# Identity products in three waits of TensorE, around the last two groups of an attention block

### Which function is being tuned?

```python
kv = jnp.concatenate([context, latents], axis=1)
q = (latents @ Wq).reshape(bsz, q_len, HEADS, HEAD_DIM).transpose(0, 2, 1, 3)
k = (kv @ Wk).reshape(bsz, kv_len, KV_HEADS, HEAD_DIM).transpose(0, 2, 1, 3)
v = (kv @ Wv).reshape(bsz, kv_len, KV_HEADS, HEAD_DIM).transpose(0, 2, 1, 3)
q = rms_norm(q, q_norm_w)
k = rms_norm(k, k_norm_w)
...
scores = jnp.einsum('bhgqd,bhkd->bhgqk', qg, k) * scale
probs = jax.nn.softmax(scores.astype(jnp.float32), axis=-1).astype(q.dtype)
out = jnp.einsum('bhgqk,bhkd->bhgqd', probs, v)
...
return out @ Wo
...
x = x + _L0_xattn_ref(_layernorm(x, axis=-1), ctx_4096, ...)
x = x + _L0_attn_ref(_layernorm(x, axis=-1), ...)
x = x + _L0_ffn_ref(_layernorm(x, axis=-1), ...)
```

### What does the change do?

`keep_clock` can write to a bank that its caller names. It is called in three more places: 8 identity products ahead of the row sums of group 6 (behind a wait for the last of the key sums, since bank 3 held keys and values), 5 ahead of the transposes of the last group's maxima, and 9 ahead of the row sums of group 7. Their results are read by nobody.

```diff
-            def keep_clock(n):
-
+            def keep_clock(n, to=bank[1]):
 
                 for _ in range(n):
-                    nc.tensor.matmul(bank[1][:, 0:P], ident[:, :], ident[:, :], start=True, stop=True)
+                    nc.tensor.matmul(to[:, 0:P], ident[:, :], ident[:, :], start=True, stop=True)
...
                         values_weighted(g * TILES + j)
                         if j == TILES - 1:
+                            if g == GROUPS - 2:
+                                pe.wait_ge(k_ms_ok, GROUPS * TILES)
+                                keep_clock(8, bank[3])
+                            if g == GROUPS - 1:
+                                keep_clock(9, key_bank)
                             row_sums(g)
...
                     keys_values(n - 1)
+                if g == GROUPS - 2:
+                    keep_clock(5, bank[3])
                 if more:
                     tops_transposed(g + 1)
```

### Where does the old version spend its time?

One profiled execution on the slowest core, in us unless ns is written; L12 is line 12 of the kernel. 1 busy time (PEld: TensorE's weight loads), 2 busy tenths in 40 slices (PEclk: granted clock), 3 DMA queues, 4 the chain that ended last, 5 costly groups with the idle time before them and its releaser, 6 DMA issues.

```text
span 658.0 us, 11558 instructions
## 1 busy us (share of the span) xinstructions
PE 630.5 (96%) x3727; PEld 519.0 (79%) x3727; DVE 451.8 (69%) x998; ACT 431.5 (66%) x925; POOL 422.6 (64%) x392
## 2 busy tenths in 40 slices
PE   7898899999999999999999999999988999999986
PEld 7887778888888888888888888888654798888853
DVE  4544687686768677866866786677767589756632
ACT  4665478656856784876578477747743589777650
POOL 0661079739837983886498378829935269987760
PEclk9999999999999999999999999999978899999999
DMA  9511002102010210111020101101191486466100
GB/s 299 186 53 46 0 1 98 65 2 86 11 66 1 97 66 1 64 33 65 1 97 17 48 2 65 65 2 64 60 423 61 194 311 243 173 249 253 67 1 16
DMA packets 14587, 60.07 MB, mean 91 GB/s; under 512 B 2112, under 2 KB 6976, under 8 KB 8640
## 3 DMA queue, kind: packets, MB, share of 16 engines
q1 hardware_dynamic: 14528, 59.34, 24.5%
HBM read 59.07 MB, written 0.26 MB: 90 GB/s over the span
## 4 chain that ended last, share of the span: by engine, by line
PE 70%; DVE 9%; POOL 8%; issue 6%; ACT 5%; DMA 1%; SPq 0%; DVEq 0%; ACTq 0%; POOLq 0%
PE bank L1329 16%; PE bank L1331 16%; PE bank L1330 16%; PE bank L1439 7%; POOL xn L609 5%; PE bank L1544 4%; PE bank L1594 3%; DVE cacc L1244 2%; PE bank L1392 2%; DVE top L1054 2%; PE bank L1657 1%; PE bank L1453 1%; DVE pe_in L1070 1%; DMA pe_in<-in_ctx_t 1%; ACT cacc L915 1%
## 5 line engine op out<-in xcount | busy, mean ns | idle before, releaser
L609 POOL TENSOR_TENSOR xn<-xn,pe_in 128x512 f32<-128x512 f32 x114 | 153.9, 1350 | 8.6 <-ACT pe_in L789 3.9
L1329 PE MATMUL bank<-wkv_hi,kv_hi 128*128 128x256 f32 x544 | 155.2, 285 | 4.2 <-DVE junk L1027 2.4
L783 ACT ACTIVATE pe_in<-bank,k_rs 128x512 f32<-128x512 f32 x136 | 93.3, 686 | 93.3 <-DVE top L1054 76.8
L1331 PE MATMUL bank<-wkv_hi,kv_lo 128*128 128x256 f32 x544 | 153.7, 283 | 0.0
L1330 PE MATMUL bank<-wkv_lo,kv_hi 128*128 128x256 f32 x544 | 153.5, 282 | 0.0
L1329 PEld LDWEIGHTS bank<-wkv_hi,kv_hi 128*128 128x128 f32 x544 | 103.2, 190 | 9.6 <-DVE junk L1027 3.1
L1054 DVE SCALAR_TENSOR_TENSOR top<-bank,k_rs,top 128x512 f32<-128x512 f32 x128 | 95.5, 746 | 19.4 <-PE bank L1331 17.3
L569 POOL TENSOR_TENSOR wx_lo<-wx_raw,wx_hi 128x512 fp32r<-128x512 f32 x60 | 80.6, 1344 | 41.4 <-ACT wx_hi L728 40.6
L1330 PEld LDWEIGHTS bank<-wkv_lo,kv_hi 128*128 128x128 f32 x544 | 103.3, 190 | 4.7
L1331 PEld LDWEIGHTS bank<-wkv_hi,kv_lo 128*128 128x128 f32 x544 | 103.3, 190 | 0.0
L789 ACT ACTIVATE pe_in<-pe_in 128x512 f32<-128x512 f32 x136 | 85.9, 635 | 21.4 <-DVE pe_in L1070 21.4
(11 more groups left out here) (191 smaller groups left out, 1286.0 us busy)
## 6 DMA issues: line engine op xcount, KB each, us to landing
w_in<-in_w_xbc SPq DMA_DIRECT2D x12, 1024.0 KB, 6.9
wx_raw<-in_wq SPq DMA_DIRECT2D x8, 1024.0 KB, 4.9
wx_raw<-in_wo SPq DMA_DIRECT2D x8, 1024.0 KB, 4.8
w_in<-in_w_gate SPq DMA_DIRECT2D x8, 1024.0 KB, 5.2
w_in<-in_w_out SPq DMA_DIRECT2D x8, 1024.0 KB, 6.0
wkv_raw<-in_wkv SPq DMA_DIRECT2D x8, 512.0 KB, 3.5
pe_in<-in_ctx_t SPq DMA_DIRECT2D x7, 512.0 KB, 9.0
gate<-in_norm_w SPq DMA_DIRECT2D x1, 2048.0 KB, 6.7
```

Source lines behind the costliest of these rows:

```text
L609: nc.gpsimd.tensor_tensor(xn[:, :], before, pe_in[:, j, :], ALU.add).then_inc(sum_ok, 1)
L783: nc.scalar.activation(pe_in[:, j, :], score_bank(n)[:, :], ACT.Copy, scale=k_rs[g % 2][:, j:j + 1])\
L1329: nc.tensor.matmul(dst, a_hi, b_hi, start=start, stop=False)
L1331: return nc.tensor.matmul(dst, a_lo, b_hi, start=False, stop=stop)
```

### How fast was the old version?

| | before |
|---|---|
| time, median of 3 | 656.79 us |
| the profiled execution: its time, its span | 659.74 us, 658.0 us |
| TensorE busy | 630.5 us, 96% of the span |
| VectorE, ScalarE, GpSimd busy | 451.8, 431.5, 422.6 us |
| granted clock, mean of the execution | 0.989 |
| granted clock, 475 to 480, 480 to 485, 485 to 490 us | 0.94, 0.50, 0.88 |
| granted clock, 490 to 505 us | 1.00 |
| granted clock, 505 to 510, 510 to 515, 515 to 520 us | 0.67, 0.65, 1.00 |

### Faster or slower?

Run time stayed within half a per cent, down by 0.44%.

The changed kernel takes 654.35 us (median of 8 runs, 653.62 to 656.46) against 657.66 us of the kernel before (8 runs, 656.16 to 659.14). The ratio is 0.9956 with a 95% interval of 0.9940 to 0.9973, so it is faster by 2.9 us, by 1.8 to 3.9 us within the interval. (These two medians are 3.3 us apart; against 31 executions of the kernel before, whose median is 657.26 us, the difference is 2.9 us, and so is that of the median spans, 652.6 against 655.5 us.) The span of the profiled execution is 653.9 us against 658.0 us.

What follows compares the result with a forecast made beforehand. TensorE was taken to bound the kernel for most of its span; removing the slow clock was to gain 1.6 us around group 6 and 3.0 after the last sums, 656.8 - 4.6 = 652.2 us, range 650.3 to 655.3.

Steps and rivals of the forecast that it cites:

- the clock falls shortly behind these waits: After TensorE's waits of 1.42 and 2.46 us, the granted clock falls to 0.50 (480 to 485 us) and 0.67 and 0.65 (505 to 515).
- the fills take 1.8, 1.1 and 2.0 us: In the three TensorE waits, 8, 5 and 9 identity products take these times at full clock.
- The overruns: The first two fills outlast their waits by some 0.4 and 0.3 us; the third fits.
- everything behind the last shift and behind the layer norm starts earlier by the whole gain: Last group's exponentials, additions and sums follow earlier by the group 6 gain; the mixer starts earlier by the whole.
- The gain up to the last sums: Around group 6: products 1.2 us, sums about 0.4, transposes about 0.7; 2.3 us, or 1.6 after the overruns.
- The gain behind the last sums: After the last sums: twelve products 2.4 us, sums 0.3, part of the LoRA products 0.3; 3.0 us.
- The feared other side: In the three waits, clock falls despite fills, which run at half rate; adds about 5 us, 661.8 us; slower: chance 0.05.

### Why was the prediction right in direction and too large in size?

The main cause of the measured 2.9 us is TensorE's granted clock: with identity products in the three waits it falls from 1.00 (2.4 GHz) to 0.50 (1.2 GHz) less often and for a shorter time behind them. Around group 6 it fell in six of six traces without fills there and in none of five with them; behind the last sums it fell in four of five traces without fills (for some 6.8 us) and in three of six with 9 or 11 products (for 3.4 us). From the start of group 6's sums to the last sums (stretch A) took 25.3 to 26.5 us in all six traces without fills there, and 24.3 us in all five with them. From the last sums to the second layer norm's transposes (stretch B) the mean was 11.05 us over five traces without fills (8.50 once, 11.7 four times) and 9.43 us over five with 9 products (8.4 or 8.5 twice, 10.1 three times). That is 1.4 and 1.6 us, less the 0.2 us by which the 8 products overran their wait, which the first stretch doesn't contain: an estimate of 2.8 us. That it comes so near to the measured 2.9 is in part luck, as it pools a few traces of several kernels; with the three traces of before alone in place of the pooled ones it is about 2.5 us.

The timed executions say the same. Their mean clock rose from 0.9930 (31 of before) to 0.9989 (8 of the changed kernel), and the span goes with it: before, in median 657.15 us at a clock of 0.990 (8 executions), 655.6 at 0.992 (7) and 655.05 at 0.995 (16); in the changed kernel 653.9 at 0.997 (3) and 652.2 at 1.000 (5). None of the 31 reached 0.997.

Forecast were 652.2 us, in a range of 650.3 to 655.3; the measured 654.35 us lie inside the range, near its upper end.

- Where TensorE waits and that the clock falls shortly behind these waits: right. In the trace of before the clock was 0.50 from 480 to 485 us and about 0.66 from 505 to 515 us.
- That the fills take 1.8, 1.1 and 2.0 us: right. The changed kernel's chain has 1.78, 1.11 and 2.01 us. The overruns were put at 0.4 and 0.3 us and were 0.2 and 0.1 to 0.2; the fills start a little ahead of the end of the product before them (476.69 us in the timeline, where the chain ends that product at 476.86).
- That everything behind the last shift and behind the layer norm starts earlier by the whole gain: right. From the transposes to the end it was 141.06 us before and 141.04 after.
- The gain up to the last sums was put at 1.6 us after the overruns. The pair of traces has 26.49 - 24.29 = 2.2 us in the stretch, 2.0 less the overrun ahead of it; the six traces without fills give 1.4 us on average, 1.2 less the overrun. The step was sized too large for the average, by 0.4 us.
- The gain behind the last sums was put at 3.0 us. This is the step that failed, by its size: it took from one profiled execution that the clock always falls there for the whole stretch, and that 9 products always prevent it. The most there is to gain is 11.69 - 8.49 = 3.2 us. But one of the three traces of before shows 8.50 us without any fill, behind a wait of 1.67 us in place of 2.46, and three of five traces with 9 products show 10.1 us, a fall of half the length. On average it is 1.6 us.
- So 4.6 us were forecast and 2.9 measured. The trace on which the sum rested had a mean clock of 0.989 and a span of 658.0 us; of 31 timed executions of before only 8 were as low as 0.990, 16 had 0.995, and their median span was 655.5 us. The difference of that trace to the median is nearly as large as the whole gain.
- The feared other side, the clock falling in spite of fills that then run at half rate, was not seen: in every trace the fills ran at full rate. Where the clock fell, it did so after them.

Two statements bear on this. The Trainium skill, TensorE: Matmul & The Clock Gate, Part 1: The HAM clock gate (the "warmup" mystery), says that what the gate watches runs freely and "doesn't reset when your kernel starts", so that one kernel changes its rate at different points from one execution to the next. The traces agree: behind the same wait of 1.4 to 1.5 us the granted clock fell between 0.6 and 3.4 us after the start of group 6's sums in the six traces without fills there; in the second and third traces of the unchanged kernel, behind waits of 1.46 and 1.45 us, it fell 1.7 and 2.6 us after it. Stretch B of that kernel, 11.69, 8.50 and 11.68 us, is no such case, as the wait ahead of the 8.50 was shorter.

The same page of the Trainium skill, section HAM oscillation — how this bites in real kernels, counts half of a throttled time as lost. Stretch B agrees: its windows of before, 0.67 and 0.65 over 5 us each, make (0.33 + 0.35) x 5 / 0.5 = 6.8 us at half rate, and it lost 3.2 us. Stretch A of before had as long a low clock (0.94, 0.50 and 0.88 over 5 us each, 6.8 us) and lost 2.2 us, and three other traces without fills there lost 1.3 to 1.5 us by low clocks of the same length. Such a fall loses less in stretch A, perhaps because the path there also runs over other engines: TensorE waited 0.84 us for VectorE in the midst of it. That this is the reason is argued, not shown.

What stays open: each part alone brought nothing (1.0014 and 1.0005 with the fills around group 6, 0.9999 and 0.9998 with the last ones), though the sum above gives each part more than 1 us. With the fills around group 6 alone both traces had the full fall behind the last sums, and 13 of 18 executions had a clock of 0.995, which is what one full fall takes: 6.8 us at half rate, 3.4 of 655 us. So stretch B lost what stretch A gained. With the last fills alone, two of three traces show a low clock within the first 35 us, ahead of every product that the change adds, and the mean clock over 10 executions was 0.9929, no higher than before. Such an early fall also stands in one of three traces of the kernel before and in one of two with the fills around group 6 alone, but in none of the three traces with fills at both places. So a part of the measured 2.9 us may be early falls that were absent, for a reason that no run shows. Time outside the span blurs the comparison too: with the last fills alone the median span, 654.8 us, is 0.7 us under the 655.5 of before, while the time is not lower. Why the falls move so from kernel to kernel was not settled.

### What carries over to other kernels?

A wait of TensorE of 1.4 us cost up to 2.2 us more behind it, so look at the granted clock of the windows behind each wait, and price the fall stage by stage: falls of the same length (6.8 us at half rate) cost 1.3 to 2.2 us in one stretch here and 3.2 us in the other. Before a fall is put into a sum, ask in how many executions it occurs, and whether the wait ahead of it is as long in each: the mean clock of every run stands beside its time, and a profiled execution that is 2.5 us over the median holds costs that the median doesn't. Test such fills as a whole too, not only one by one, as the parts didn't add up here.

### What did the hardware show that was not expected?

- Fills don't hold the clock for certain. It fell behind 9 products (505.3 us) although TensorE had been busy for 24.95 of the 25 us from 475 to 500 us and idle for only 0.44 us ahead of the sums; and it stayed at 1.00 behind an open wait of 1.67 us in an execution of the kernel before. In none of the three traces in which the fills left no idle time ahead of the last sums did it fall there.
- A fall behind the last sums came in two lengths: 3.4 us at half rate, which cost stretch B 1.6 us, and 6.8 us, which cost 3.2 us. The mean clocks of most executions cluster likewise, at 1.000, 0.997, 0.995, 0.992 and 0.990.
- The time beyond the span differs between kernels that differ in a few instructions: in median 1.73 us before and 1.75 in the changed kernel, but 2.68 with the last fills alone and 2.5 without the 5 products. The latter's median span, 653.75 us, is 1.75 under the 655.5 of before, while its time is only 0.9 under. The cause was not looked for.
